# Moving the casts of the 1536-wide weights, and the early chunks' elementwise work, from VectorE to GpSimd

## The edit

Three edits choose another engine. In chunk 0 the cast of a weight block goes to GpSimd where K is 1536, and stays on VectorE where K is 1024. In the normalization of chunk 1 the multiplies of the odd blocks go to GpSimd, as they did from chunk 2 on. In C2 of chunks 0 and 1 three operations go to GpSimd, as they did from chunk 2 on: the product `xbh`, the copy of the last state `hc`, and the product with `gg_bf`.

```diff
@@ fetch_weight
-            P.op("vector", lambda e, o=rsv, i=stage: e.tensor_copy(o, i),
+            ceng = "gpsimd" if K == H else "vector"
+            P.op(ceng, lambda e, o=rsv, i=stage: e.tensor_copy(o, i),
                  reads=[t_ring[2 * q], t_ring[2 * q + 1]], writes=[t_ring[s]])
@@ plan_A
-                P.op("vector" if cc <= 1 else "gpsimd",
+                P.op("vector" if cc == 0 else "gpsimd",
                      lambda e, o=xnv(j, 1, T + 1), i=rot(diff2, j):
                      e.tensor_mul(o, i, rb_sb[:]),
@@ plan_c2
-            pe_ = "vector" if c <= 1 else "gpsimd"
+            pe_ = "gpsimd"
             P.op(pe_, lambda e, o=rot(xbh2, j), i=rot3(igs2, j),
                  y=tile(y_bf, j): e.tensor_mul(o, i, y),
```

## What the kernel has to compute

```python
xn = _layernorm(x, axis=-1)
# Hawk, H = 1536
gate = xn @ Wg.T ; u = xn @ Wi.T
y = causal_conv4(u, conv_w) + conv_b
ig = sigmoid(y @ lru_Wi.T + lru_bi) ; rg = sigmoid(y @ lru_Wg.T + lru_bg)
alpha = exp(-8 * softplus(lam) * rg)
beta = sqrt(1.0 - alpha ** 2 + 1e-06)
h[t] = alpha[t] * h[t-1] + beta[t] * ig[t] * y[t]
hawk = (gelu(gate) * h) @ Wo.T
# feed-forward, width 1024
xr = mu_r * xn + (1 - mu_r) * xn_prev ; xk = mu_k * xn + (1 - mu_k) * xn_prev
ffn = sigmoid(xr @ W_r.T) * (square(relu(xk @ W_k.T)) @ W_v.T)
out = x + hawk + ffn
```

## Baseline

| what | value |
|---|---|
| times of two runs | 2036.02 and 2237.96 us |
| the profiled execution's own time, its span | 2034.01 us, 2032.5 us |
| busy, share of the span | PE 76%, DVE 46%, ACT 36%, POOL 15% |
| chain that ended last | PE 56%, DVE 13%, issue 11%, ACT 10%, DMA 5%, POOL 3% |
| L269, cast on DVE, x80 | 63.2 us; median 695 ns, longest 990 ns |
| DMA issue of the stores (L273, POOL), mean | 539 to 659 ns |
| PE busy in 300 to 350 us | 17.34 us |
| PE busy in 703 to 922 us | 185.88 us |
| granted TensorE clock, the cores | 0.872 to 0.882 of full speed |

### Profiler output for the unedited kernel

The page is one execution under the profiler, slowest core; times in us unless marked ns, Lnnn a source line. Parts: engine busy times, 40 slices in busy tenths (PEclk is TensorE's granted clock), DMA queues, the critical chain, the costliest instruction groups (busy, mean ns, idle before and its releaser), DMA issues.

```text
span 2032.5 us, 22683 instructions; the slowest of 8 cores (2016.3 to 2032.5 us)
## 1 busy us (share of the span) xinstructions
PE 1538.5 (76%) x6304; PEld 634.0 (31%) x6304; DVE 942.7 (46%) x1296; ACT 731.8 (36%) x1110; POOL 309.1 (15%) x484
## 2 busy tenths in 40 slices
PE   1547433547978799779968898779967996879887
PEld 0112111213433243224423343324423442334332
DVE  7542336343436660565236461656056533556115
ACT  2112331300364334541374135432374136423452
POOL 0112000100001000320031211220032103120122
PEclk7779766769988899789989899889978998989998
DMA  4659422649532464236533564236523653345442
GB/s 115 186 162 318 157 93 79 231 122 280 174 111 74 132 198 143 69 97 198 162 91 96 154 192 123 71 109 205 156 69 108 194 166 101 96 119 166 136 119 73
DMA packets 117258, 286.77 MB, mean 141 GB/s; under 512 B 13712, under 2 KB 13712, under 8 KB 117136
## 3 DMA queue, kind: packets, MB, share of 16 engines
q1 hardware_dynamic: 93456, 228.69, 38.7%
q10 hardware_dynamic: 17280, 31.46, 4.5%
q0 software_dynamic: 6400, 25.17, 3.0%
HBM read 243.33 MB, written 41.94 MB: 140 GB/s over the span
## 4 chain that ended last, share of the span: by engine, by line
PE 56%; DVE 13%; issue 11%; ACT 10%; DMA 5%; POOL 3%; ACTq 1%; DVEq 0%; POOLq 0%; SPq 0%
PE pb L290 54%; POOL xbh L493 3%; DVE igs L497 2%; DVE igs L489 2%; DVE ring L269 2%; ACT alpha L476 2%; ACT beta L482 1%; DVE scr L524 1%; ACT beta L479 1%; DMA wi_s<-ring 1%; PE pb L349 1%; DMA wg_s<-ring 1%; DMA wr_s<-ring 1%; PE pb L353 1%; ACT scr L512 1%
## 5 line engine op out<-in xcount | busy, mean ns | idle before, releaser
L290 PE MATMUL pb<-y_bf,ring 128*128 128x512 bf16 x2304 | 515.8, 386 | 46.8 <-DVE ring L269 46.8
L290 PE MATMUL pb<-xn_bf,ring 128*128 128x512 bf16 x1536 | 349.6, 387 | 52.0 <-DVE ring L269 42.7
L290 PEld LDWEIGHTS pb<-y_bf,ring 128*128 128x128 bf16 x2304 | 227.1, 99 | 340.2 <-issue 81.9
L489 DVE SCALAR_TENSOR_TENSOR igs<-ti_hf,beta 128x512 f32<-128x512 f16 x96 | 72.8, 758 | 446.8 <-ACT beta L485 446.6
L290 PE MATMUL pb<-ka_bf,ring 128*128 128x512 bf16 x512 | 167.8, 492 | 133.0 <-DVE scr L524 92.4
L290 PE MATMUL pb<-xk_bf,ring 128*128 128x512 bf16 x512 | 157.1, 468 | 123.1 <-ACT scr L512 66.7
L290 PEld LDWEIGHTS pb<-xn_bf,ring 128*128 128x128 bf16 x1536 | 150.9, 99 | 248.6 <-issue 74.1
L415 ACT ACTIVATE u_bf<-pb 128x512 bf16<-128x512 f32 x96 | 55.5, 600 | 425.0 <-PE pb L290 307.3
L290 PE MATMUL pb<-gg_bf,ring 128*128 128x512 bf16 x768 | 174.6, 387 | 19.4 <-DVE ring L269 15.3
L497 DVE TENSOR_TENSOR_SCAN igs<-alpha,hc,xbh 128x512 f32<-128x512 f32 x96 | 123.3, 1284 | 126.9 <-POOL xbh L493 124.4
L426 DVE SCALAR_TENSOR_TENSOR scr<-u_bf,cv_sb,scr 128x512 f32<-128x512 bf16 x192 | 144.3, 751 | 20.8 <-DVE scr L421 0.9
(11 more groups left out here) (72 smaller groups left out, 1382.5 us busy)
## 6 DMA issues: line engine op xcount, KB each, us to landing
ring<-lwi_s SPq DMA_DIRECT2D x84, 384.0 KB, 3.3
ring<-lwg_s SPq DMA_DIRECT2D x84, 384.0 KB, 3.4
ring<-wi_s SPq DMA_DIRECT2D x84, 256.0 KB, 4.0
ring<-wg_s SPq DMA_DIRECT2D x84, 256.0 KB, 2.6
ring<-wo_s SPq DMA_DIRECT2D x56, 384.0 KB, 3.2
out<-x_sb ACTq DMA_DIRECT2D x64, 256.0 KB, 3.8
x_sb<-x ACTq DMA_DIRECT2D x56, 256.0 KB, 8.0
ring<-wr_s SPq DMA_DIRECT2D x56, 256.0 KB, 3.0
```

What stands on the lines that cost most here:

```text
L290: return e.matmul(p[:, :], rsv[:, kh * 128:(kh + 1) * 128], v, start=st, stop=sp)
L489: e.scalar_tensor_tensor(o, i, 1.0, b, ALU.add, ALU.mult),
```

## Timing with the edit

The kernel now needs 1.2% less time.

The kernel with the change takes 2011.54 us (median of 11 runs), against 2036.95 us before (10 runs): ratio 0.9876, 95% interval 0.9849 to 0.9903, so about 25 us less. In some executions of most of these kernels four of the eight cores ran at a lower granted clock and the time was longer (2220.8 us at 0.76 in one of the kernel before); the ratios leave these out. The times are those of the slowest core, and the interval of the ratio puts the gain between 20 and 31 us; the median core of the profiled executions gained 18.7 us (2024.4 to 2005.7).

What follows compares the result with a forecast made beforehand. TensorE was taken to bound the steady chunks; weight loading, casts and waits chunk 0, where the change acts. Terms of -15, -7 and +3 summed to -19 us: 2018 us predicted, from 2034 to 2036, range 1998 to 2046.

Steps and rivals of the forecast that it cites:

- Start of the second gate half: Chunk 0, gate blocks 6 to 11: casts no longer wait for token-shift operations, so this half starts about 15 us earlier.
- Output projection: Chunk 0: casts run ahead instead of queueing behind additions; about 3.7 us per block instead of 4.56, 7 us less.
- Price of the cast: 1536-column cast on GpSimd: 1.7 us estimated by column and input, 3.5 by column alone, against 0.96 on VectorE.
- the way to the other side: Cast takes 3.5 us or more: 24 gate blocks lose 20 us, output projection gains nothing, time near 2050 us.
- The gates' pace of 3.3 us per block: Gate stages of chunk 0: each block takes 3.3 us, under which a 1.7 us cast hides.
- First gate half: Chunk 0: GpSimd copies of the last xn column precede the first cast, so this half loses about 3 us.
- Chunk 1, counted as nothing: Moved multiplies in chunk 1: later chunks already use GpSimd there at the same pace, so nothing is counted.
- the casts on GpSimd wait only for the normalizing multiplies: Chunk 0, second gate half: moved casts wait only for chunk 1's normalizing multiplies, the last ending at 321.7 us on VectorE.

Runs made afterwards that it cites:

- E2: Not a run but a stage of the kernel: from the first to the last operation on a result of `wv`, woven with the elementwise work around the scan.

## Afterwards

### Why the prediction was right, and where its terms were off

The forecast was 19 us less, 2018 us; the kernel became about 25 us faster, 2011.54 us, ratio 0.9876. The direction, the range and the mechanism held. That the terms added up so nearly is partly luck: within their stages two gains came out larger than forecast and a loss smaller, and another loss had been left out. (The sum of 19 us, taken from 2034 to 2036 us, gives 2015 to 2017 and not 2018.)

**The main cause.** In chunk 0 the casts of the gate weights (`lwi`, `lwg`) of blocks 6 to 11 stood in VectorE's list behind the token-shift operations of chunk 1, which mix each time step with the one before it. TensorE waited 29.36 us for the first of them. With the change they stand on GpSimd behind that engine's four normalizing multiplies and no longer behind the token-shift operations, and TensorE waits 13.30 us. That the place in the list counts, and not which engine casts, is shown by a kernel that leaves all work on VectorE and only plans the token-shift operations between those casts: TensorE waited 12.38 us, and the time fell by 16 us (ratio 0.9921). Moving only the elementwise operations, with all casts left on VectorE, gave 5 us (0.9977); moving only the casts gave 40 us (0.9798).

**Start of the second gate half, forecast 15 us earlier.** Right: from the last cast of the first half to the first of the second it took 107.5 us instead of 125.5, 18 us less. The moved elementwise operations alone shortened this stretch to 121.2 us; beside the moved casts they lengthen it, as told below.

**Output projection, forecast 3.7 us per block and 7 us less.** From the first to the last cast it takes 27.9 us instead of 33.6, 4.0 us from cast to cast, and the first of these casts comes another 5.2 us earlier, 3.8 of them because it is not queued behind the last vector operations of the stage before (67.1 us after the last gate cast, 70.9 with these casts back on VectorE). But this did not carry to the end: with only these eight casts put back on VectorE the kernel took 0.9889 of the time before, which can't be told from 0.9876, and the median of cores 0 to 3 took 2002.1 us against 2001.0. Chunk 1 was 4.3 us shorter there, 3.6 us of it before its first `wr` result was read. The forecast stopped at the end of the stage; why the next chunk starts later after a faster output projection was not isolated.

**Price of the cast, taken as 1.7 us with 3.5 us as the way to the other side.** It measured 1.47 us for 1536 columns, so estimating by column and input came near and the slower outcome did not occur. (That outcome's 2050 us is more than its terms: with 20 us lost at the gates, 3 before them and no gain in the output projection they come to some 2043; the rest was VectorE being slowed, which had no number. The gates' pace of 3.3 us per block was nearer 3.5, 38.1 us over eleven casts.) In the Trainium skill, page "GPSIMD Engine Reference", section 4.1 Engine selection, two-input elementwise work is put at about twice VectorE's time and one-input work at roughly line rate. The trace has 1.7 times for the two-input multiply, 1152 ns against about 690, and 1.5 times for the one-input cast, 1467 against 959 ns, so the cast came nearer to VectorE's time without reaching it.

**First gate half, forecast 3 us longer.** The loss was expected ahead of the first of its casts, behind small copies on GpSimd. TensorE's wait there, from the last matmul of `wg` to the first of the gates, is 2.2 us in both kernels (medians over the eight cores); from the first to the twelfth cast it grew by 0.8 us, from 39.2 to 40.0, within what equal programs differ by here.

**Chunk 1, counted as nothing.** This is the step that failed: that chunk 1 runs at the pace of the later chunks, so that nothing is lost by doing as they do. Before, chunks 1 and 2 had equal lengths, 221.3 and 221.2 us, but not equal parts. In chunk 1 the first result of `wr`, a weight early in the chunk, was read 27.1 us after the output addition that ended chunk 0, in chunk 2 after 24.2. Chunk 1 made up for it later: between the first and the last operation on a result of `wv` (stage E2, woven with C2, the elementwise work around the scan) it took 34.0 us instead of 35.4, with its C2 on VectorE. Where the casts alone were moved, this part took 33.6 us; where the elementwise work alone was moved, 35.4. With the change chunk 1 has a slow entry (29.2 us) and the slow C2 (35.4 us), and it takes 226.8 us: 2.0 and 1.4 of the 5.5 us, while the other 2.0 are spread over the rest of the chunk and were not traced to a cause. The elementwise moves alone lengthened chunk 1 by 2.2 us.

**What the forecast passed over: two edits work against each other.** It said that the casts on GpSimd wait only for the normalizing multiplies, and took the end of these at 321.7 us as given. It did not see that one of the three edits is what makes the casts wait for them. The casts alone gave 0.9798, 40 us instead of 25. With the whole change except that the odd normalizing multiplies of chunk 1 stay on VectorE, the cast begins at 294.71 us instead of 322.10, TensorE begins the second gate half at 309.67 us instead of 324.54, and chunk 0 ends 23 us earlier than with the whole change; its ratio is 0.9829 with a wide interval (0.9748 to 0.9909). The median of cores 0 to 3, 1976.2 to 1982.2 us over its four runs against 1996.4 to 2007.1 with the whole change, is clearer. So the four multiplies ahead of the casts take back some 20 us, about half of what the casts gain.

### What to carry to other kernels

An operation that another engine waits for is priced by what stands ahead of it in its engine's list, not by its own duration: here the cast itself became 0.5 us slower on the other engine, yet the kernel gained, and a reordering within the old engine alone gave 16 us. When several operations move to one engine, write down that engine's new list first; here four multiplies of 1.3 to 1.6 us, each waiting for VectorE, kept the casts back by 27 us (322.10 against 294.71). Follow a gain past the end of its stage: the 9 us of the output projection left about 1. Equal totals of two stages are no proof that they are alike: compare their parts.

### What the hardware showed that I had not expected

VectorE's two-input operations were slowed beside the GpSimd casts, single ones by more than a microsecond. Groups of DVE in 320 to 345 us before, and in 320 to 347 us after (count, busy us, mean ns, idle before):

```profile
L401 DVE SCALAR_TENSOR_TENSOR xr_bf<-diff,cv_sb,xn_bf 128x512 bf16<-128x512 f32 x8 | 6.0, 751 | 0.8
L405 DVE SCALAR_TENSOR_TENSOR xk_bf<-diff,cv_sb,xn_bf 128x512 bf16<-128x512 f32 x8 | 6.0, 745 | 0.0
```
```profile
L402 DVE SCALAR_TENSOR_TENSOR xr_bf<-diff,cv_sb,xn_bf 128x512 bf16<-128x512 f32 x8 | 11.3, 1413 | 0.8
L406 DVE SCALAR_TENSOR_TENSOR xk_bf<-diff,cv_sb,xn_bf 128x512 bf16<-128x512 f32 x8 | 9.5, 1193 | 0.0
```

From the timelines of DVE and of POOL after, one such pair:

```profile
341.56 2.05 DVE L402 SCALAR_TENSOR_TENSOR xr_bf<-diff,cv_sb,xn_bf 128x512 bf16<-128x512 f32 x1
343.53 0.74 DVE L406 SCALAR_TENSOR_TENSOR xk_bf<-diff,cv_sb,xn_bf 128x512 bf16<-128x512 f32 x1
```
```profile
341.60 1.47 POOL L270 CAST ring<-ring 128x1536 bf16<-128x1536 f32 x1 [0.21 <-PE pb L291]
```

The operation that meets the cast takes 2.05 us, 1.3 us over its usual 0.75, while the cast keeps its 1.47; in other meetings the cast is the longer one, up to 1.98 us. The Trainium skill, page "SBUF — State Buffer", section "SBUF: two separate sides", says that VectorE and GpSimd share a pair of ports as an exclusive lock, that a VectorE operation with two inputs in SBUF (the on-chip memory) takes it against a GpSimd operation that reads SBUF, and that whichever comes second waits for the whole instruction. The lengthening fits that; by these start times VectorE was 0.04 us ahead, so the rows do not show the order, and no run here tests the rule by itself. The 16 operations shown took 8.8 us longer, off the path: TensorE was at work on the second gate half meanwhile. Over the whole kernel the operations that stayed on VectorE took 18 us longer in sum, so that moving 70 us of work lowered the sum of its durations by only 52 us.
